# The second attention's first steps placed inside the channel mix, and the expert choice and three experts' weights placed in the attention's tail

**Profile.** One profiled execution on the slowest core, in us unless ns is written; L12 is line 12 of the kernel. 1 busy time (PEld: TensorE's weight loads), 2 busy tenths in 40 slices (PEclk: granted clock), 3 DMA queues, 4 the chain that ended last, 5 costly groups with the idle time before them and its releaser, 6 DMA issues. The chain is left out here.

```text
span 1607.1 us, 38278 instructions
## 1 busy us (share of the span) xinstructions
PE 1381.1 (86%) x12965; PEld 1155.6 (72%) x12994; DVE 1166.4 (73%) x2820; ACT 941.7 (59%) x2055; POOL 1084.7 (67%) x826
## 2 busy tenths in 40 slices
PE   2799999999858866989889898735999999999996
PEld 2577777777646644666666665435999999999996
DVE  4488888888948854999999999673555556655563
ACT  0588887887823335666666665372555555555553
POOL 3888888988225523767677777524777777777774
PEclk7799999999989987999999999767999999999998
DMA  5777777788210016545355464097777777778774
GB/s 198 161 190 213 187 189 209 174 204 222 87 33 0 0 46 131 126 107 124 102 113 118 98 135 84 15 384 263 210 216 212 206 214 217 212 207 229 211 203 113
DMA packets 115620, 255.71 MB, mean 159 GB/s; under 512 B 14880, under 2 KB 74528, under 8 KB 109280
## 3 DMA queue, kind: packets, MB, share of 16 engines
q1 hardware_dynamic: 74832, 151.32, 36.4%
q0 software_dynamic: 37440, 102.26, 23.1%
q10 hardware_dynamic: 3280, 1.25, 0.3%
HBM read 193.70 MB, written 61.08 MB: 159 GB/s over the span
## 5 line engine op out<-in xcount | busy, mean ns | idle before, releaser
L1199 POOL TENSOR_TENSOR c_pr<-c_ex,c_rden 128x1024 f32<-128x1024 f32 x128 | 253.2, 1982 | 130.4 <-DVE c_rden L1256 129.7
L2014 PE MATMUL e_ps_y<-e_w_high,e_hT 128*128 128x256 f32 x1248 | 231.5, 285 | 10.4 <-DMA e_w_low<-weights_low,low_at 10.0
L1998 PE MATMUL e_ps_h<-e_rowsT,e_w_high 128*128 128x256 f32 x1248 | 238.5, 284 | 1.7 <-DMA e_w_low<-weights_low,low_at 1.7
L1831 ACT ACTIVATE e_h<-e_ps_h,e_b_now 128x256 f32<-128x256 f32 x312 | 129.6, 466 | 168.6 <-PE e_ps_h L1998 153.8
L333 ACT ACTIVATE a_pr<-a_masked,a_nmx 128x256 f32<-128x256 f32 x512 | 216.9, 499 | 2.7 <-DVE a_nmx L484 2.7
L1889 POOL DMA_INDIRECT e_w_low<-weights_low,low_at x156 | 162.2, 1040 | 61.3 <-issue 36.0
L1998 PEld LDWEIGHTS e_ps_h<-e_rowsT,e_w_high 128*128 128x128 f32 x1248 | 200.9, 192 | 2.1 <-issue 2.1
L2014 PEld LDWEIGHTS e_ps_y<-e_w_high,e_hT 128*128 128x128 f32 x1248 | 191.0, 189 | 14.3 <-issue 13.9
L484 DVE CUSTOM_DVE_ANT_0 a_masked<-a_ps_s,a_mask_f 128x256 f32<-128x256 f32 x512 | 186.3, 420 | 6.8 <-PE a_ps_s L648 3.8
L1935 DVE TENSOR_TENSOR e_hT<-e_h,e_hT 128x512 fp32r<-128x512 f32 x156 | 108.1, 693 | 109.1 <-ACT e_hT L1839 108.1
L1237 DVE TENSOR_REDUCE c_mxb<-c_ps_s 128x64 bf16<-128x1024 f32 x128 | 153.0, 1195 | 46.6 <-PE c_ps_s L1361 43.8
(11 more groups left out here) (229 smaller groups left out, 3083.8 us busy)
## 6 DMA issues: line engine op xcount, KB each, us to landing
a_w_whole<-in_w SPq DMA_DIRECT2D x16, 1024.0 KB, 8.4
weights_low<-a_w_low SPq DMA_DIRECT2D x16, 1024.0 KB, 5.5
w<-in_w SPq DMA_DIRECT2D x8, 2048.0 KB, 22.5
a_k_stacked<-k_parts SPq DMA_DIRECT2D x96, 128.0 KB, 7.0
c_k_stacked<-k_parts SPq DMA_DIRECT2D x96, 128.0 KB, 4.4
k_parts<-a_k_parts SPq DMA_DIRECT2D x16, 384.0 KB, 8.3
q_parts<-a_q_parts SPq DMA_DIRECT2D x16, 384.0 KB, 8.9
a_q_stacked<-q_parts SPq DMA_DIRECT2D x16, 384.0 KB, 4.7
```

The source lines that it names most:

```text
L1199: pool.tensor_tensor(pr[:, i, :, qs].rearrange("p h q -> p q h"), ex[:, i % 2, qs, :], rden[:, (2 * i + u) % DENS, :].unsqueeze(2).to_broa ...
L1831: last = act.activation(h[:, p % 2, i, :], ps_h[:, f, :], ACT.Relu, bias=b1[:, f:f + 1])
L1998: last = pe.matmul(ps_h[:, f, :], w1_pair((w_high, w_low)[a], p)[:, c, P * (f % 2):P * (f % 2 + 1)], rowsT[b][:, c, :], start=c == 0 and ( ...
L2014: last = pe.matmul(ps_y[:, t, :], hT[a][:, p % 2, i, P * t:P * (t + 1)], w2_pair((w_high, w_low)[b], p)[:, i, :], start=p == 0 and t == 0 ...
```

**Starting point.**

| what | before |
|---|---|
| median of 3 runs (lowest to highest) | 1607.61 us (1605.79 to 1609.01) |
| the profiled execution's own time / its span | 1608.93 us / 1607.1 us |
| mean granted TensorE clock, share of full speed | 0.951 |
| busy, share of the span: TensorE, VectorE, ScalarE, GpSimd | 86%, 73%, 59%, 67% |
| DMA | 255.71 MB, 159 GB/s over the span |

**Computes.**

```python
# x, ctx: 16 x 256 x 256 float32; 16 heads of 16; 8 experts of width 1024, top 2
x = x + attention_over_keys(layernorm(x), ctx, mask, ...)          # stage A
x = x + channel_mix(layernorm(x), W_r, W_k, W_v, mu_r, mu_k)       # stage B
q, k, v = heads(layernorm(x) @ Wq.T + bq), heads(ctx @ Wk.T + bk), heads(ctx @ Wv.T + bv)
probs = softmax(q @ k.T / sqrt(16), axis=1)                        # stage C: over the heads
x = x + (probs @ v) @ Wo.T + bo
n = layernorm(x)                                                   # stage D
logits = n @ router_w + router_b
scores, idx = top_k(logits, 2); gates = softmax(scores)
x = x + sum over the two chosen experts e of gate_e * (relu(n @ W1[e] + b1[e]) @ W2[e] + b2[e])
```

**Change tried.** A class `Heads` takes over the buffers, semaphores and first steps of the second attention; they are allocated beside those of the channel mix. The last seven batches of the mix are unrolled, and each carries some of these steps at fixed places in each engine's order. The queries and keys of batches 0 and 1 are projected, split and stacked there, the values of batch 0 projected, and the rows of batches 0 to 2 normalized. The attention then starts with its scores. In the attention's tail VectorE chooses experts for tiles 0 to 27, ScalarE normalizes 8 tiles and issues two of the stores of x, and the transfer queue loads the weights of experts 0 to 2; the biases b1 and b2 and the routing constants are loaded with the attention's weights in the channel mix. The routing chooses for the 4 last tiles alone, with some of its small operations merged or moved behind the one-hot chunks.

```diff
+EARLY = 3
+CHOSEN = NT - 2 * QT
+ROWS_EARLY = 8
+def choose(dve, kit, tiles, told, rstd, br, order):      # 14 dependent operations on the given tiles
...
+    def first_stacks(self, sp):
+        self.k.write(sp, 0, 0)
+        self.q.write(sp, 0, 0)
+        self.k.stack(sp, 0, 0)
+        self.q.stack(sp, 0, 0)
+        self.k.write(sp, 1, 1)
+        self.q.write(sp, 1, 1)
+        sp.wait_ge(self.v_ready, 1)
+        self.load_ctx(sp, 2, 0)
+        self.k.stack(sp, 1, 1)
+        self.q.stack(sp, 1, 1)
...
 def channel_mix: batches
-            with eng.Fori(1, B - 2, 2) as b:
+            with eng.Fori(1, T0 - 1, 2) as b:                # T0 = B - 7
                 body(b, 1, False, False)
                 body(b + 1, 0, False, False)
-            body(B - 1, 1, False, True)
+            for b in range(T0, B):
+                body(b, b % 2, False, b == B - 1)
...
 channel_mix, ScalarE, behind turned(b + 1) and ahead of gates(b)
+                if step == 0:
+                    heads.deviations(act, 0, FIRST)
+                if step == 1:
+                    k.take_part(act, 0, 0, 1, heads.k_ps, next_k, heads.bk)
+                    heads.take_xnT(act, 0, next_b)
+                if step == 2:
+                    q.take_part(act, 0, 0, 1, heads.q_ps, next_b, heads.bq)
+                    k.take_part(act, 1, 1, 0, heads.k_ps, next_k, heads.bk)
+                if step == 3:
+                    k.take_part(act, 1, 1, 2, heads.k_ps, next_k, heads.bk)
+                    heads.take_v(act, 0, 0, next_b)
...
 channel_mix, ScalarE, behind gates(b)
+                if step == 0:
+                    k.take_part(act, 0, 0, 0, heads.k_ps, next_k, heads.bk)
+                    act.wait_ge(heads.shift_ready, 3)
+                    heads.normalize(act, 0)
...
 channel_mix, TensorE, behind turn(b + 1)
+                if step == 0:
+                    (mean of the router's weights)
+                if step == 1:
+                    k.subtract(pe, 0, 0, 0, next_k, heads.minus_i)
+                    heads.step_xnT(pe, 0, next_b)
+                if step == 2:
+                    q.subtract(pe, 0, 0, 0, next_b, heads.minus_i)
+                    heads.step_k(pe, 1, 1, next_k)
+                if step == 3:
+                    k.subtract(pe, 1, 1, 1, next_k, heads.minus_i)
+                    heads.step_v(pe, 0, 0, next_b)
+                if step == 4:
+                    heads.step_q(pe, 1, next_b)
+                if step == 5:
+                    q.subtract(pe, 1, 1, 1, next_b, heads.minus_i)
...
 channel_mix, TensorE, behind the output product
+                if step == 0:
+                    heads.step_k(pe, 0, 0, next_k)
+                if step == 1:
+                    k.subtract(pe, 0, 0, 1, next_k, heads.minus_i)
+                    heads.step_q(pe, 0, next_b)
+                if step == 2:
+                    q.subtract(pe, 0, 0, 1, next_b, heads.minus_i)
+                    k.subtract(pe, 1, 1, 0, next_k, heads.minus_i)
+                if step == 3:
+                    heads.step_xnT(pe, 1, next_b)
+                if step == 4:
+                    q.subtract(pe, 1, 1, 0, next_b, heads.minus_i)
...
 attend_heads, transfer queue, at its end
-            for b in range(B - 4, B):
-                save_x(b)
-            sp.wait_ge(x_saved, 16 * B)
+            save_x(B - 4)
+            save_x(B - 3)
+            sp.wait_ge(s_ps, B * N)
+            sp.wait_ge(v_ready, B)
+            for e in range(EARLY):
+                sp.dma_start(kit.w[:, e, :, :], ...).then_inc(kit.w_in, 16)
...
 attend_heads, VectorE, tail
             for t in range(QT):
                 add_rows(B - 1, 1, t)
                 wait_added(B - 1, 1, t)
                 take_stats(B - 1, 1, t)
                 wait_stats(B - 1, 1, t)
                 aggregate(B - 1, 1, t)
+                if t == 0:
+                    dve.wait_ge(row_shift, 3)
+                    dve.wait_ge(lg_ready, CHOSEN)
+                    choose(dve, kit, slice(0, CHOSEN), chosen, kit.rstd[:, 0, :], ...)
...
 route
-            for e in range(E):
+            for e in range(EARLY, E):
                 sp.dma_start(kit.w[:, e, :, :], ...).then_inc(kit.w_in, 16)
-            for buf, n in ((kit.b1, "b1"), (kit.b2, "b2")):
-                sp.dma_start(buf[:, :, :], d[n]).then_inc(kit.w_in, 16)
...
+            choose(dve, kit, LATE, chosen, rstd[:, 0, :], br, order)          # LATE = slice(CHOSEN, NT)
```

More of the change, by code:

```diff
@@ L69, in keep_rows, with spread @@
     dve.tensor_scalar(kit.mv[:, tiles, :], aggr[:, :, :], 1.0, None, ALU.mult)
+def choose(dve, kit, tiles, told, rstd, br, order):
+    every = [P, tiles.stop - tiles.start, E]
+    lg, low, hit = kit.lg[:, tiles, :], kit.low_hit[:, 0, tiles, :], kit.low_hit[:, 1, tiles, :]
+    top, first_at = kit.top[:, tiles, :], kit.first_at[:, tiles]
+    order_b = order[:, :].unsqueeze(1).to_broadcast(every)
+    def spread(v):
+        return v.unsqueeze(2).to_broadcast(every)
+    dve.tensor_tensor(lg, lg, spread(rstd[:, tiles]), ALU.mult).then_inc(told, 1)
+    dve.wait_ge(told, 1)
+    dve.tensor_tensor(lg, lg, br[:, :].unsqueeze(1).to_broadcast(every), ALU.add).then_inc(told, 1)
+    dve.wait_ge(told, 2)
+    for i in range(2):
+        n = 6 * i + 2
+        of = low if i else lg
+        one_hot = kit.one_hot[:, i, tiles, :]
+        dve.tensor_reduce(top[:, :, i], of, AX.X, ALU.max).then_inc(told, 1)
+        dve.wait_ge(told, n + 1)
+        dve.tensor_tensor(hit, of, spread(top[:, :, i]), ALU.is_equal).then_inc(told, 1)
+        dve.wait_ge(told, n + 2)
+        dve.tensor_tensor(hit, hit, order_b, ALU.mult).then_inc(told, 1)
+        dve.wait_ge(told, n + 3)
+        dve.tensor_reduce(first_at, hit, AX.X, ALU.min).then_inc(told, 1)
+        dve.wait_ge(told, n + 4)
+        dve.tensor_tensor(one_hot, order_b, spread(first_at), ALU.is_equal).then_inc(told, 1)
+        dve.wait_ge(told, n + 5)
+        if i == 0:
+            dve.scalar_tensor_tensor(out=low, in0=one_hot, scalar=-3e38, in1=lg, op0=ALU.mult, op1=ALU.add).then_inc(told, 1)
+            dve.wait_ge(told, n + 6)
+        else:
+            dve.tensor_tensor(kit.taken[:, tiles, :], kit.one_hot[:, 0, tiles, :], one_hot, ALU.add).then_inc(told, 1)
 class Split:
@@ L730, in _, with __init__, sb, sem @@
             step_y(B - 1)
-def channel_mix(nc, kit, d):
+class Heads:
+    def __init__(self, nc, ctx, kit, d):
+        def sb(n, shape, dt=F32):
+            return ctx.enter_context(nc.sbuf_tensor("c_" + n, shape, dt))
+        def sem(n):
+            return nc.alloc_semaphore("c_" + n)
+        self.kit, self.d = kit, d
+        self.q, self.k = Split(nc, ctx, "c_q", kit.q_parts_d, Q_PIECES), Split(nc, ctx, "c_k", kit.k_parts_d, K_PIECES)
+        self.wq, self.wk, self.wv = (sb(n, [P, KC, D]) for n in ("wq", "wk", "wv"))
+        self.wo = sb("wo", [P, KC, D])
+        self.bq, self.bk = sb("bq", [P, KC]), sb("bk", [P, KC])
+        self.bv, self.bo = sb("bv", [P, D]), sb("bo", [P, D])
+        self.minus_i = sb("minus_i", [P, P], BF16)
+        self.wr, self.mean_of, self.wr_centred = sb("wr", [P, KC, E]), sb("mean_of", [P, P]), sb("wr_centred", [P, KC, E])
+        self.rstd = sb("rstd", [P, 2, NT])
+        self.shift_mean = sb("shift_mean", [P, 2, NT])
+        self.ctxT = sb("ctxT", [P, 2, KC, S])
+        self.xn = sb("xn", [P, QT, D])
+        self.xnT = sb("xnT", [P, KC, S])
+        self.va = sb("va", [P, 2, QT, H // 2, 6 * DK])
+        self.w_in, self.misc_in, self.constants_in = sem("w_in"), sem("misc_in"), sem("constants_in")
+        self.ctx_in = [sem("ctx_in0"), sem("ctx_in1")]
+        self.setup, self.var_ready, self.sd_ready, self.zeros_ready = sem("setup"), sem("var_ready"), sem("sd_ready"), sem("zeros_ready")
+        self.shift_ready = sem("shift_ready")
+        self.xn_ready, self.xnT_ps, self.xnT_ready = sem("xn_ready"), sem("xnT_ps"), sem("xnT_ready")
+        self.k_ps, self.q_ps, self.v_ps, self.v_ready = sem("k_ps"), sem("q_ps"), sem("v_ps"), sem("v_ready")
+        self.wr_mean, self.wr_ready = sem("wr_mean"), sem("wr_ready")
+    def load_weights(self, sp):
+        d = self.d
+        for buf, n in ((self.bq, "bq"), (self.bk, "bk"), (self.bv, "bv"), (self.bo, "bo")):
+            sp.dma_start(buf[:, :], d[n]).then_inc(self.misc_in, 16)
+        sp.dma_start(self.wr[:, :, :], d["wr"].rearrange("(c p) e -> p c e", p=P)).then_inc(self.misc_in, 16)
+        for buf, w in ((self.wk, "wkT"), (self.wq, "wqT"), (self.wv, "wvT"), (self.wo, "woT")):
+            sp.dma_start(buf[:, :, :], d[w].rearrange("(c p) n -> p c n", p=P)).then_inc(self.w_in, 16)
+        self.load_ctx(sp, 0, 0)
+        self.load_ctx(sp, 1, 1)
+        for n, buf in self.kit.constants.items():
+            sp.dma_start(buf[:, :], d[n]).then_inc(self.constants_in, 16)
+        for buf, n in ((self.kit.b1, "b1"), (self.kit.b2, "b2")):
+            sp.dma_start(buf[:, :, :], d[n]).then_inc(self.kit.w_in, 16)
+    def load_ctx(self, sp, b, par):
```

(166 more changed lines are left out.)

395 lines of the change are left out of this document (165 added, 230 removed).

**After the run.** The kernel now needs 2.8% less time.

The changed kernel takes 1561.51 us (median of 4 runs, 1560.69 to 1562.42) against 1608.15 us before (4 runs): a ratio of 0.9719, 95% interval 0.9707 to 0.9730, so 45 us gained by the ratio (the two medians are 46.6 us apart). The profiled execution's span is 1560.6 us, its mean granted TensorE clock 0.96.

| stretch | before, us | after, us | difference |
|---|---|---|---|
| start to the first scores of the second attention | 617.88 | 589.40 | -28.5 |
| first scores to the start of the routing | 427.47 | 427.77 | +0.3 |
| start of the routing to the first gather | 59.45 | 42.14 | -17.3 |
| first gather to the end | 502.3 | 501.3 | -1.0 |

The account below looks back on a forecast made before the run. It took two gaps as the time to shorten: the one before the second attention's scores gives 23 us, the routing, ended by transfers and then by arithmetic, 16. 1607.6 - 23 - 16 = 1568.6, predicted 1569 us, range 1556 to 1584.

Parts of the forecast that it names:

- 34 us leave the path: Between the mix's last operation and the second attention's first scores: of 34.9 us only a barrier of about 1 us stays.
- 11 us stay in the mix: Last seven batches of the mix: moved work adds 6 us on TensorE and 5 us of ScalarE waits.
- The first gap: Mix's last operation at 582.97 us to second attention's first scores at 617.88 us; forecast to give 34 - 11 = 23 us.
- TensorE's work, 14 us with 8 absorbed: Mix's last batches: five projections at 1.99 us and about 4 us of small products; six batches absorb 8, 6 us stay.
- the 1.36 us counted: TensorE's holes in a mix batch: 0.84 us before the key product, 0.52 us before the output product's weight loads.
- ScalarE's waits, 5 us: Mix's last batches: a square root between sigmoids and a dozen splits in fixed order with the gates, estimated at 5 us.
- Transfers end the routing; with three experts' weights and the biases moved the queue gains about 18 us and stops being last.: Routing: weights' issue takes 25.12 us before the rows' stores; moving part ahead gains about 18 us, then arithmetic ends it.
- The shorter choice saves 8 to 9 us and the gather comes 16 us sooner.: Routing: choosing four tiles instead of 32, and shorter waits, save 8 to 9 of 20.7 us; gather near 1088 us.
- The tail takes the early weights and the choice.: Attention's tail: early weights and choice have no cost in the sum; only the slower case has them delay it 5 us.
- The way to slower: Mix's last seven batches: locked engine orders cost 48 us instead of 11, tail 5 us later; near 1611 us, chance 0.03 slower.

**Why the gain was forecast too small.**

The main cause of the outcome is the overlap. The second attention's preparation, the loading of its weights and then a chain of short steps that pass between TensorE, ScalarE and the transfer queue, ran alone for 34.9 us between the mix and the scores, and inside the mix's last batches it costs about 6 us. With the preparation taken out of the batches again and done behind them, its weights loaded early all the same, the first scores came 28.0 us later, at 617.44 us, and the kernel took 1592.1 us instead of 1561.4.

These 28.0 us are not all the overlap's. That kernel keeps the order of steps that was made for the batches of the mix, and needs 35.9 us from its first projection to its first scores; the kernel before needed 25.6. With the weights early and the order of the kernel before, the first scores would come near 607 us, an estimate from these two traces (581.55 + 25.6) that no run tests. By it about 18 of the 28.5 us gained ahead of the first scores are the overlap and about 11 the early weights.

The second cause is the routing, 17.3 us, and it needs the early weights above all: with these alone taken back the kernel took 1577.9 us, with the early choice alone taken back 1566.2 us, with both 1576.7 us.

Point by point:

- **"34 us leave the path."** Right: 33.9 us. The distance from the mix's last operation to the first scores went from 34.9 to 1.0 us.
- **"11 us stay in the mix."** This is the step that failed: the mix's last batches stretched by 6.1 us, and its end moved by 5.4 us, as these batches began 0.7 us sooner. The first gap gave 28.5 us instead of 23, and this is 5.5 of the 7.5 us by which the forecast of 1569 us missed 1561.5; 1.3 us more came from the routing. Both terms of the 11 us were too large.
  - *TensorE's work, 14 us with 8 absorbed.* A group of eight products was priced by its busy time, 1.99 us, but such groups follow each other at 1.73 us from start to start (the projection at 552.01, the next product at 553.74), since neighbouring groups overlap in the trace. With them the moved work comes to about 12 us, not 14. The hole per batch was a little larger than the 1.36 us counted: three such groups and the transposes take 5.6 us of a batch's 7.11, so 1.5 us were free. The extra was 3.3 us in the four batches where TensorE has no hole left, and 0.8 us in the one ahead of them: about 4 us, not 6.
  - *ScalarE's waits, 5 us*, an estimate that no row stood behind. Waits show only in the batch with the square root, and cost 2.2 us there: this much went away with the square root put behind the gates and TensorE's wait for the router's mean gone. That second wait, 1.99 us, is not ScalarE's either: VectorE read the mean only behind its own mixing. In the batches that hold the splits TensorE never waits for ScalarE, so the splits cost nothing.
- **"Transfers end the routing; with three experts' weights and the biases moved the queue gains about 18 us and stops being last."** Right. From the start of the routing to the end of its transfers it was about 57 us and is now about 39, and the placement ends 2 us behind them, at 1058.05 us. With the weights back in the routing it took 56.8 instead of 42.1 us.
- **"The shorter choice saves 8 to 9 us and the gather comes 16 us sooner."** Right: the placement starts 9.3 us sooner in the routing, the gather 17.3. The early choice by itself is worth 2.5 us of that stretch and, with the weights late, nothing: then the routing took the same 56.8 us with and without it. Of the 9.3 us, 3.3 are the choice; the rest lies in merged and moved small operations and a shorter wait for ScalarE's exponentials, which were not tested apart.
- **The tail takes the early weights and the choice.** The forecast left the tail out of its sum, and the attention's stretch grew by 0.3 us. The margin is thin: 0.7 us of VectorE's time was left.
- **The way to slower**, fixed orders that lock the engines against each other for 48 us, did not come: the longest of the seven batches took 10.1 us.

The Trainium skill, on the page "ScalarE: Activation LUTs", section "What ACT_TABLE_LOAD costs", puts a switch of tables at 1283 ns for the load and about 1380 ns for a drain. The load agrees, 1.28 us. The drain does not show: the second load ends at 540.77 us and the gates start at 540.78. So here the measurement decides: the two switches took 2.6 us, where an estimate from the page's figures gives 5.3.

What stays open: stretches that hold the same or nearly the same instructions differ between the eight traces. The experts' stretch took 501.3 to 504.0 us, the attention's stretch 427.5 to 430.4 us, and the key product of batch 9 started at 529.2 to 532.0 us. So the trace of the kernel with the early choice taken back is 3.1 us longer, with 2.6 us more in the experts' stretch and 2.1 us less ahead of the first scores; and the trace of the kernel with TensorE's wait for the mean removed is 6.0 us longer, 5.4 of them in the experts' and the attention's stretches. No run isolates why.

**What to carry to other kernels.**

A serial preparation between two stages is worth most when it moves into the last loop bodies of the stage ahead. Price it there by start-to-start distances on the engine with the smallest hole, not by busy times (here 1.73 for 1.99 us a group), and add the waits of the one step that changes a table (2.2 us with those it overlapped). Where transfers and arithmetic run side by side, shorten the later one first and look again: here the early choice was worth nothing until the weights were early. An engine's wait in a fixed order can't be priced alone; taking one away can lead straight into the next. And a run that moves work back but keeps its new order prices the order too.

**What the runs showed of the hardware that was not expected.**

- Removing TensorE's wait for the router's mean made the mix slower by 1.6 us, in one trace. The engine ran on without a stop until 539.9 us, then waited 2.2 us for ScalarE, and its granted clock was 0.65 over 542 to 546 us, a mean of the levels 2.4 and 1.2 GHz; in the changed kernel, where a wait of 1.99 us lay 3 us earlier, the clock stayed at 1.00. The Trainium skill, "TensorE: Matmul & The Clock Gate", section "What's actually happening", says that the clock is gated by how busy the array has been of late, and that this gate has two levels only. The trace agrees with both: the clock fell behind a wait, and the products there took 3.04 and 2.47 us, between the 1.9 us and the 3.7 us that the same shape takes at either level. The two products cost 1.7 us more than at full clock, which is all of the 1.6 us.
- The same preparation is dearer when it stands alone. Done behind the mix in the same order, it had a granted clock of 0.65, and four of the five projections took 2.7 to 3.8 us; inside the mix it was 1.00 and all took 1.9 to 2.0.
